# GpSimd adds the rotation products, ScalarE copies the keys of tiles 4 to 7

**Profile.** One profiled execution on the slowest core, in us unless ns is written; L12 is line 12 of the kernel. 1 busy time (PEld: TensorE's weight loads), 2 busy tenths in 40 slices (PEclk: granted clock), 3 DMA queues, 4 the chain that ended last, 5 costly groups with the idle time before them and its releaser, 6 DMA issues.

```text
span 188.1 us, 4521 instructions; the slowest of 8 cores (186.7 to 188.1 us)
## 1 busy us (share of the span) xinstructions
PE 175.5 (93%) x1697; PEld 105.4 (56%) x1697; DVE 151.9 (81%) x324; ACT 101.6 (54%) x234; POOL 111.5 (59%) x122
## 2 busy tenths in 40 slices
PE   7989977999999998999999999999999897999994
PEld 2447732454545544445555554765555676888772
DVE  6599879978797876579788898639999999887674
ACT  2147764579899769868484824333305322434440
POOL 6388410099999999960543629987376774613200
DMA  4829999999400000000000000221000220000001
GB/s 108 223 53 256 263 280 331 321 299 336 149 0 3 2 0 3 0 0 3 0 3 0 5 0 0 52 44 21 17 0 10 48 47 2 0 3 0 0 0 56
DMA packets 13684, 13.83 MB, mean 74 GB/s; under 512 B 5632, under 2 KB 12000, under 8 KB 13408
## 3 DMA queue, kind: packets, MB, share of 16 engines
q1 hardware_dynamic: 12960, 13.03, 24.9%
q10 hardware_dynamic: 704, 0.52, 1.1%
HBM read 12.24 MB, written 0.26 MB: 66 GB/s over the span
## 4 chain that ended last, share of the span: by engine, by line
POOL 28%; DVE 25%; PE 25%; issue 6%; ACT 1%; POOLq 0%; DVEq 0%; ACTq 0%
POOL work L1917 6%; POOL t L1915 6%; POOL t L1919 5%; PE psum L822 4%; PE psum L789 3%; PE psum L938 3%; PE psum L757 3%; DVE mneg L1520 3%; PE psum L744 2%; DVE area L1675 2%; DVE area L1673 2%; DVE mneg L1596 2%; DVE area L1653 2%; POOL area L1924 2%; PE psum L698 2%
## 5 line engine op out<-in xcount | busy, mean ns | idle before, releaser
L1304 ACT ACTIVATE area<-psum 128x320 f32<-128x320 f32 (+1 forms) x96 | 42.2, 496 | 9.9 <-PE psum L744 8.5
L1596 DVE TENSOR_REDUCE mneg<-psum 128x1 f16<-128x1024 f32 x31 | 37.1, 1220 | 9.5 <-PE psum L698 9.5
L744 PE MATMUL psum<-area 128*128 128x320 f16 (+1 forms) x96 | 27.7, 330 | 0.7 <-ACT area L1304 0.4
L757 PE MATMUL psum<-area 128*32 128x160 f32 (+1 forms) x512 | 22.3, 292 | 0.1
L698 PE MATMUL psum<-area 128*128 128x512 f16 x62 | 18.5, 381 | 0.2 <-DVE mneg L1520 0.2
L1915 POOL TENSOR_SCALAR t<-area,thr 128x1408 f16<-128x1408 f32 (+2 forms) x4 | 12.1, 3034 | 10.2 <-DVE thr L1531 10.1
L757 PEld LDWEIGHTS psum<-area 128*32 128x32 f32 x512 | 12.7, 109 | 9.2 <-issue 5.9
L744 PEld LDWEIGHTS psum<-area 128*128 128x128 f16 x96 | 9.0, 97 | 15.6 <-ACT area L1304 8.2
L1932 POOL TENSOR_TENSOR area<-area 128x512 f32<-128x512 f32 (+1 forms) x11 | 13.9, 1268 | 6.2 <-DVE area L1653 5.0
L938 PE MATMUL psum<-wo_s,area 128*128 128x256 f32 x64 | 15.1, 381 | 0.2 <-ACT area L1349 0.2
L515 POOL TENSOR_TENSOR area<-area 128x512 f32<-128x512 f32 x8 | 8.4, 1048 | 11.6 <-DVE area L1689 11.6
(11 more groups left out here) (154 smaller groups left out, 412.8 us busy)
## 6 DMA issues: line engine op xcount, KB each, us to landing
wq_s<-wq SPq DMA_DIRECT2D x1, 2048.0 KB, 12.2
area<-f1w SPq DMA_DIRECT2D x2, 1024.0 KB, 19.5
wo_s<-wo SPq DMA_DIRECT2D x1, 2048.0 KB, 23.6
area<-w SPq DMA_DIRECT2D x2, 704.0 KB, 8.3
area<-x_in SPq DMA_DIRECT2D x4, 256.0 KB, 7.5
area<-vals SPq DMA_DIRECT2D x32, 32.0 KB, 1.9
area<-w SPq DMA_DIRECT2D x1, 640.0 KB, 10.8
wk_s<-wk SPq DMA_DIRECT2D x1, 512.0 KB, 8.2
```

Source lines behind the costliest of these rows:

```text
L744: MM(bank(score_bank(step, part))[:, 0:heads * group_size(step)], KT[:, j, kt * P:(kt + 1) * P], q, start=True, stop=True).then_inc(st_rea ...
L757: last = MM(psum[QD * h:QD * h + QD, 7, 0:n], V0[:, kt, GJ[r][1], :], prob0[:, step % PR, h * n:(h + 1) * n], start=(kt == 0), stop=(kt == ...
L1304: act.activation(prob0[:, step % PR, part * n:(part + 1) * n], bank(score_bank(step, part))[:, 0:n], ACT.Exp, scale=float(D0) ** -0.5).the ...
L1596: dve.tensor_reduce(mneg[:, which:which + 1], psum[:, b:b + 2, :], AX.XY, ALU.max, negate=True).then_inc(max_done, 1)
```

**Old kernel.**

| | before |
|---|---|
| median of 3 executions | 190.1 us |
| lowest, highest | 189.94, 207.68 us |
| the profiled execution's own time | 189.86 us |
| its span (slowest core) | 188.1 us |
| busy TensorE, VectorE | 175.5 us (93%), 151.9 us (81%) |
| busy GpSimd, ScalarE | 111.5 us (59%), 101.6 us (54%) |
| VectorE busy from 10 to 20 us and from 20 to 30 us | 9.48 us, 7.89 us |
| GpSimd busy from 10 to 20 us and from 20 to 30 us | 8.55 us, 1.71 us |

**Computes.**

```python
def _apply_rope(x, position_ids, theta=10000.0):
    dim_half = hd // 2                       # hd = 16
    ...
    x0, x1 = (x_rot[..., 0], x_rot[..., 1])
    rotated = jnp.stack([x0 * cos - x1 * sin, x0 * sin + x1 * cos], axis=-1)
    return jnp.concatenate([rotated, x[..., dim_half:]], axis=-1)

x = x + attn0(layernorm(x))     # 16 query heads, 4 key heads, head size 16
x = x + ffn0(layernorm(x))      # weights made ternary: round(w / mean|w|), so each needs the mean of |w|
x = x + attn1(layernorm(x))     # 32 query heads, 8 key heads, head size 64, window of 32 keys back
x = x + ffn1(layernorm(x))      # ternary weights, GELU
```

**Modification.** VectorE makes only the three products of a rotation and writes them to one of two buffers of `ropeA` and `ropeB`; GpSimd adds them (`rope_sum`). The copies of keys for tiles 4 to 7 go from VectorE to ScalarE (`move_late_k`, with a semaphore of its own). On ScalarE the last tile's `move_qkv` and `qk_high` and two of the key copies stand ahead of `weight_sum(0)`, two key copies behind it. On VectorE `rope0(1)` stands ahead of `ln_norm(4)`, and `ln_norm(6)` ahead of `rope0(3)`.

```diff
+        ropeA = cut(2 * HD0 * 8).rearrange("p (r h d) -> p r h d", r=2, h=HD0)
+        ropeB = cut(2 * HD0 * 8).rearrange("p (r h d) -> p r h d", r=2, h=HD0)
...
# TensorE, turn_qk
-                    if ready is kT_ready and u > QTILES:
+                    if ready is kT_ready and u > QTILES + 2:
+                        e.wait_ge(kT_late_moved, u - 5)
+                    elif ready is kT_ready and u > QTILES:
                         e.wait_ge(moved, u - 1)
# TensorE, slot(0)
-                    e.wait_ge(kT_moved, NK)
+                    e.wait_ge(kT_late_moved, NK // 2)
# ScalarE
+            def move_late_k(u):
+                e.wait_ge(kT_ready, u + 1)
+                act.copy(KT[0:TW, :, u * P:(u + 1) * P],
+                         bank16(key_bank(u))[0:TW, 0:4 * P].rearrange("p (h s) -> p h s", h=4)).then_inc(kT_late_moved, 1)
...
             qk_high(6)
+            move_qkv(7)
+            move_late_k(4)
+            qk_high(7)
+            move_late_k(5)
             weight_sum(0)
-            move_qkv(7)
-            qk_high(7)
+            move_late_k(6)
+            move_late_k(7)
             for n in range(1, 4):
                 weight_sum(n)
# VectorE, rope0
                 e.wait_ge(v0_out, u + 1)
-                if u >= QR:
-                    e.wait_ge(hi_done, u - QR + 1)
-                    e.wait_ge(lo_done, u - QR + 1)
-                if u >= 1:
-                    e.wait_ge(rope_done, u)
+                if u >= 2:
+                    e.wait_ge(rope_done, u - 1)
...
-                e.wait_ge(rope_mul, u + 1)
-                dve.tensor_tensor(qk32[:, u % QR, h0:, 0:8], ropeA[:, h0:, :], ropeB[:, h0:, :], ALU.add).then_inc(rope_done, 1)
# VectorE, order
-            for n in range(2, 5):
+            for n in range(2, 4):
                 ln_norm(e, 0, n)
             rope0(1)
+            ln_norm(e, 0, 4)
             ln_norm(e, 0, 5)
...
+            ln_norm(e, 0, 6)
             rope0(3)
-            ln_norm(e, 0, 6)
...
             rope0(7)
-            move_k(4)
-            first_half_max(1)
-            move_k(5)
-            first_half_max(2)
-            move_k(6)
-            first_half_max(3)
-            move_k(7)
-            first_half_max(4)
+            for n in range(1, 5):
+                first_half_max(n)
# GpSimd
+            def rope_sum(u):
+                h0 = 0 if u < QTILES else H0
+                e.wait_ge(rope_mul, u + 1)
+                if u >= QR:
+                    e.wait_ge(hi_done, u - QR + 1)
+                    e.wait_ge(lo_done, u - QR + 1)
+                pool.tensor_tensor(qk32[:, u % QR, h0:, 0:8], ropeA[:, u % 2, h0:, :], ropeB[:, u % 2, h0:, :], ALU.add).then_inc(rope_done, 1)
...
-            for n in range(6):
+            for n in range(5):
                 ln_pow(e, 0, n)
+            rope_sum(0)
+            ln_pow(e, 0, 5)
+            rope_sum(1)
             qk_low(0)
+            rope_sum(2)
             qk_low(1)
             ln_pow(e, 0, 6, 2)
-            for n in range(2, 8):
-                qk_low(n)
+            for n in range(3, 8):
+                rope_sum(n)
+                qk_low(n - 1)
+            qk_low(7)
```

More of the change, by code:

```diff
@@ L188, in build @@
         osum = sb("osum", [P, GN])
-        area3 = shared("area3", 3200)
+        area3 = shared("area3", 3520)
         cut = area3()
@@ L194, in build @@
         qk32 = cut(QR * HD0 * D0).rearrange("p (r h d) -> p r h d", r=QR, h=HD0)
-        ropeA = cut(HD0 * 8).rearrange("p (h d) -> p h d", h=HD0)
-        ropeB = cut(HD0 * 8).rearrange("p (h d) -> p h d", h=HD0)
+        ropeA = cut(2 * HD0 * 8).rearrange("p (r h d) -> p r h d", r=2, h=HD0)
+        ropeB = cut(2 * HD0 * 8).rearrange("p (r h d) -> p r h d", r=2, h=HD0)
         T16 = cut(QR * HD0 * TW, F16).rearrange("p (r h d) -> p r h d", r=QR, h=HD0)
@@ L269, in build @@
         kT_moved = sem("kT_moved")
+        kT_late_moved = sem("kT_late_moved")
         half_ready = sem("half_ready")
@@ L1557, in rope0 @@
                 pair = qk.rearrange("p h (i two) -> p h i two", two=2)
-                rb = ropeB[:, h0:, :].rearrange("p h (i two) -> p h i two", two=2)
+                rb = ropeB[:, u % 2, h0:, :].rearrange("p h (i two) -> p h i two", two=2)
                 sn = s0[:, u, :].rearrange("p (i two) -> p i two", two=2)
-                dve.tensor_tensor(ropeA[:, h0:, :], qk, c0[:, u, :].unsqueeze(1).to_broadcast([P, nh, 8]), ALU.mult)
+                dve.tensor_tensor(ropeA[:, u % 2, h0:, :], qk, c0[:, u, :].unsqueeze(1).to_broadcast([P, nh, 8]), ALU.mult)
                 for o in range(2):
@@ L1889, in _ @@
             pool.tensor_copy(id16[:], id32[:]).then_inc(id16_done, 1)
-            for n in range(6):
-                ln_pow(e, 0, n)
+            def rope_sum(u):
[5 more added lines that the diff above has]
+                pool.tensor_tensor(qk32[:, u % QR, h0:, 0:8], ropeA[:, u % 2, h0:, :], ropeB[:, u % 2, h0:, :], ALU.add).then_inc(rope_done, 1)
             def qk_low(u):
@@ L1937, in add_bias @@
                 pool.tensor_tensor(x[:, t, :], x[:, t, :], b2r[:], ALU.add).then_inc(b2_done, 1)
+            for n in range(5):
+                ln_pow(e, 0, n)
+            rope_sum(0)
+            ln_pow(e, 0, 5)
+            rope_sum(1)
             qk_low(0)
+            rope_sum(2)
             qk_low(1)
             ln_pow(e, 0, 6, 2)
-            for n in range(2, 8):
-                qk_low(n)
+            for n in range(3, 8):
+                rope_sum(n)
+                qk_low(n - 1)
+            qk_low(7)
             ternary(0)
```

**Predicted.** VectorE was taken to bound the kernel from 26 to 33 us. Key copies and last tile on ScalarE (1.5 us) plus adds off VectorE (0.3 us) gave 1.8 us off 190.1: 188.3 us, between 187.3 and 189.8.

**Effect.** Change in run time: +0.85%.

| | before | after |
|---|---|---|
| median time | 190.02 us | 191.63 us |
| lowest, highest of the executions | 189.66, 207.68 us | 191.35, 191.88 us |
| the profiled execution's time, its span | 189.86, 188.1 us | 191.35, 189.6 us |
| busy VectorE | 151.9 us | 147.6 us |
| busy GpSimd | 111.5 us | 113.8 us |

The change makes the kernel slower: the ratio is 1.0085, 95% interval 1.0071 to 1.0099. I had forecast 188.3 us, within 187.3 to 189.8. The 207.68 us is an execution in a slower state that some executions of every kernel fall into; such executions are left out of ratios and counts.

What follows compares the result with a forecast made beforehand.

Steps and rivals of the forecast that it cites:

- VectorE bounds 26 to 33 us: From 26 to 33 us VectorE was said to bound the kernel, idle until ScalarE has copied the last tile out.
- a shift of GpSimd's ternary work: GpSimd's ternary work from 37.80 us heads a gapless chain to about 83 us, so gains ahead should move the whole kernel.
- most of that is swallowed: GpSimd's busiest stretch: added sums of about 0.5 us each mostly cost nothing, as TensorE takes the last queries' parts well after.
- My strongest way to the slower side: Three in-order GpSimd sums of 0.5 us delay queries and last keys, weight sums push into first exponentials; near 191.3 us.
- the late copies: Key copies moved to ScalarE, last tile ahead of the weight sum: second half's first maximum at about 29.0, 1.5 us earlier.
- The adds taken off VectorE: Additions of tiles 0 to 2, up to 0.34 us each, leave VectorE; may bring everything before the stage forward some 0.3 us.

**Why the prediction was wrong.**

**Main cause.** The kernel went from 190.02 to 191.63 us because the sums given to GpSimd, which runs its program in order, delay a small operation that other engines wait for: the reciprocal roots with which VectorE normalises key tiles 6 and 7. Ahead of the roots there are now three sums of rotation products (1.58 us together on core 0), and GpSimd's wait between the splits of tiles 0 and 1 grew from 0.64 to 0.97 us. So the roots start at 18.84 us instead of 17.02; VectorE idles 1.73 us for them, TensorE gets tiles 6 and 7 and the last queries later, and the first maximum of scores starts at 25.67 us instead of 24.65. With the roots alone moved ahead of the third sum and of the split of tile 1, all else as in the change, the kernel took 190.00 us, 0.9939 of the kernel before (0.9907 to 0.9971), against 1.0085 (1.0071 to 1.0099) for the change. Cores at full clock (a mean granted clock of TensorE of at least 0.995) lose only about 0.4 us by all this. The larger part of the 1.6 us comes with TensorE's clock, which now falls on some core in every execution (below).

**What bounds the stage, and that a gain is passed on.** I had said that VectorE bounds 26 to 33 us, and that a shift of GpSimd's ternary work (it makes the feed-forward weights ternary) moves the whole kernel. The second holds: core 1 starts that work at 39.30 us of 189.6, the slowest core before at 37.80 of 188.1, which leaves 150.3 us in both. The first holds only for the kernel before. Behind the change the stage starts late, and ScalarE's copies are what ends its wait.

**The step that failed: "most of that is swallowed".** I had priced the sums that move to GpSimd (0.5 us each; the three large ones took 0.52 to 0.53 on core 0) and set them against TensorE's slack for the last queries: TensorE takes these well after GpSimd has split them, so a later split would cost little. For the splits that holds. With the roots moved ahead the split of tile 2 still started at 18.73 us instead of 17.70, and cores at full clock were 1.0 us shorter than before the change. It fails for what else stands behind the sums in the same program: I never followed the roots of tiles 6 and 7, which came 1.82 us later. Through VectorE's wait for them the slack for the queries went too: TensorE's transposes of tile 2, which before waited for a copy by VectorE at 21.18 us, waited 0.67 us for GpSimd's split and started at 22.25.

My strongest way to the slower side (three in-order sums of 0.5 us delay queries and last keys, ScalarE's late copies push weight sums into the first exponentials, 191.3 us) had the engine and the amount right, since the sums are 1.58 of the roots' 1.82 us. It did not name the roots, and its second half is not borne out: the late copies alone made the kernel faster. That its 191.3 us lies so near the time is luck: the fallen clock, with which the time came about, is no part of it. My range, 187.3 to 189.8 us, left no room for a slower kernel at all.

**The step that was mis-sized: the late copies, 1.5 us.** I had let ScalarE copy the keys of tiles 4 to 7 and take the last tile ahead of the weight sum, for 1.5 us. With that half of the change alone the kernel took 189.68 us (0.9957, 0.9941 to 0.9972), cores at full clock gained 0.4 us, and on core 0 the first maximum of the second half started 0.33 us earlier. I took 0.35 us for a key copy on ScalarE, near VectorE's share in the chain of waits; the instruction takes 0.57 us there and about 0.40 on VectorE, and one of them stands ahead of the weight sum and two behind it. The weight sum also began later than I reckoned (26.74 us, since the last cast waits for VectorE's last rotation, which itself waits behind a maximum). By the Trainium skill, "VectorE: DVE Perf Modes", section "The TRN2 errata — SBUF-src ops pay a fixed extra latency per instruction", a copy out of PSUM costs ScalarE 172 cycles at 1.2 GHz and one more per element, an estimate of 0.57 us for 512 elements. The trace agrees (0.57 and 0.58 us).

**The adds taken off VectorE, 0.3 us.** No run shows this term by itself. With the roots moved, cores at full clock took 186.9 us; with VectorE's additions kept and the late copies alone, 187.5. But the two kernels differ in the additions, their buffers and the order on GpSimd and VectorE, so the 0.6 us belong to all of these together.

**What I had not thought of: the clock.** In each of the 12 executions of the changed kernel that count, one to five cores had a mean granted clock of TensorE below 0.995. In the profiled one core 1 was at 1.2 instead of 2.4 GHz from 22 to nearly 29 us, behind 3 us in which the engine was busy for 0.53, 0.75 and 0.58 us. Such a core is 1.5 us longer than the others (189.75 against 188.25 us), and the time is the slowest core's. In the kernel before the clock falls too, but in 6 of 31 executions, and these six took 191.45 to 192.27 us, as long as the changed kernel (medians 191.63 and 191.64), while the other 25 took 189.86 to 191.15. So by this comparison, which is not an experiment, most of the 1.6 us is that a rare fall became a constant one. The late roots have a part in that. Of the eight falls in the traces of kernels with late roots and unfilled gaps, seven start at 22 to 23 us, behind the gaps that the late roots leave. With the roots moved ahead, TensorE had no gap at 19 to 22 us, and 7 of 80 cores fell (in 6 of 10 executions) instead of 29 of 96.

With the gaps at 19 to 22 us filled by four matmuls on zeros, the kernel took 191.35 us, ratio 1.0038 (1.0002 to 1.0075), and cores at full clock kept 0.25 us of loss against before. That run doesn't settle the split, as the clock still fell in it, in another stretch. There, near 13.5 us, TensorE waits 0.47 or 1.0 us for a copy of ScalarE, which itself had waited for GpSimd's first sum; with VectorE adding, no traced core shows this wait. It is a second cost of the in-order sums that I had not followed. That it causes those falls is only argued: all four that were traced stand behind a wait of 1.0 us, but 17 other cores had the same wait and fell elsewhere or not at all. Why one core falls and its neighbour with the same gaps does not was not tried.

**What was excluded.** With the key copies back on VectorE and the first weight sum back in its place, the kernel still took 192.18 us (1.0079), so the second half of the change is not the loss. With VectorE's products of tile 3 put back ahead of the normalisation and the roots still late, it took 191.56 us against 191.64 beside it, and the first maximum of scores came only 0.13 us sooner behind the roots, so this part of VectorE's new order is small. Its other part, the products of tile 1 ahead of a normalisation, was not tried alone.

**What to carry to other kernels.**

When work is handed to another engine, list what stands behind it in that engine's program and ask for each item who waits for it, not only for the results that the moved work itself feeds. Here a short operation that released two engines stood behind 1.58 us of new work, and it fitted into the 0.97 us in which the engine was idle just ahead. Price each operation on the engine that gets it, from a row of that engine, not from the row of the engine that gives it away. And where a kernel runs on eight cores and the slowest counts, look at TensorE's busy share in the stretch that a change thins out: a delay of about half a microsecond on every core came with 1.6 us of time here, as some core also lost its clock in every execution.

**What the runs showed of the hardware.**

Two kinds of VectorE instruction that only touch SBUF, the on-chip buffer, grew while GpSimd ran a two-input operation. With the products of tile 3 put back ahead of the normalisation and the roots still late, two normalisations of 128x256 took 1.57 us together, beside a split of 1.28 us on GpSimd; without that neighbour one takes 0.40 us. In the kernel before, an addition of 128x32 on VectorE took 0.91 us on core 0 at 18.00 us, and 0.19 us at 20.19 us. The long one ended at 18.91 us, just behind a split of GpSimd that ran from 17.70 to 18.85 us. The Trainium skill, "SBUF — State Buffer", section "SBUF: two separate sides", says that VectorE, when it uses both of its ports or has two SBUF inputs, shares a port pair with GpSimd as an exclusive lock, held for a whole instruction; the addition's end agrees with it. What the lock was worth in the time of this kernel, no run shows.

The clock also fell in the kernel before, in 6 of 31 executions, and there too the fallen cores were about 2 us longer (189.95 and 189.7 against 187.9 and 187.8 us). The fall at 15 to 18 us that the run with the early roots showed on one core came behind a microsecond with 0.34 us of TensorE work at 13 to 14 us; in the same run two cores with 0.07 and 0.19 us there kept their clock.
